# Latent attention: the context's values of all sequences made between cross and causal attention and kept in DRAM

### What is the reference?

```python
x = x + _L0_attn_ref(_layernorm(x))                       # 16 heads of 8, "genetic fitness" softmax
x = x + _L0_xattn_ref(_layernorm(x), ctx, ctx)            # cross attention, 16 heads, rotary
x = x + _L0_ffn_ref(_layernorm(x))                        # gated, quantised by one global maximum
x = x + _L1_attn_ref(_layernorm(x))                       # causal attention, 16 heads
x = x + _L1_xattn_ref(ctx, _layernorm(x), mask, ...)      # latent attention
x = x + _L1_ffn_ref(_layernorm(x))                        # quantised to a 6-bit grid

def _L1_xattn_ref(x, latents, mask, ...):                 # x is the context here
    x = layer_norm(x, ln_x_w, ln_x_b)
    latents = layer_norm(latents, ln_l_w, ln_l_b)
    q = latents @ Wq                                      # 128 x 512, 8 heads of 64
    kv = jnp.concatenate([x, latents], axis=1) @ Wkv      # (128 + 128) x 1024
    k, v = jnp.split(kv, 2, axis=-1)
    q, k = l2norm(q) * q_scale, l2norm(k) * k_scale       # per head
    sim = where(full_mask, q @ k.T * 8, max_neg)
    out = (softmax(sim) @ v).reshape(b, m, 512)
    return layer_norm(out @ Wo, ln_o_w, ln_o_b)
```

### What was edited?

The context's moments are taken on VectorE in the first attention (units 16 to 31), all sixteen square roots at once on GpSimd, which then normalises `ctx` in place during cross attention. TensorE turns it four sequences at a time in units 29 to 32, and ScalarE writes it back into `ctx` with the norm's weight and bias. Sixteen value products (`ctx_value`) are spread over the end of cross attention, the hidden layer and the first units of causal attention, where four of them stand in the place of matmuls that nothing reads. ScalarE copies each into one of four buffers (the two halves of the two `va`, by then free), and it is stored to `ctx_v` in DRAM. In the latent stage a DMA loads the values of one sequence into `va`, a turn of the loop ahead. The norm, the turn and the value product of the context leave the latent loop; its keys are made from `ctx` directly. The stores of the output are issued up to four turns later. What is left out of the diff is of the same kind: counts of waits and removed calls.

```diff
--- before.py
+++ after.py
...
@@ -178,10 +182,13 @@
         loT = flat_l[:, 3072:3584].rearrange("p (c t) -> p c t", c=4)
         va = [t[:, :, :].rearrange("p b d -> p (b d)")[:, 0:2 * LH * (LD + 1)]
               .rearrange("p (f h e) -> p f h e", f=2, e=LD + 1) for t in (xnT, ghat)]
-        lcT, cn = xcT, gfT
-        cst = many(2, "cst", [128, 6])
-        cmv = many(2, "cmv", [128, 2])
-        crs = many(2, "crs", [128, 2])
+        lcT = xcT
+        cst = sb("cst", [128, 6])
+        cmv = sb("cmv", [128, B, 2])
+        crs = sb("crs", [128, B, 2])
+
+        ctx_v = nc.dram_tensor("ctx_v", (B, 128, LH * (LD + 1)), fp32, kind="Internal").ap()
+        vout = [va[i][:, f, :, :] for i in range(2) for f in range(2)]
         lmx = many(2, "lmx", [128, 4])
         lmm = many(2, "lmm", [128, 128], bf16)
         lmT = many(2, "lmT", [128, T], bf16)
@@ -261,9 +268,20 @@
             sp.dma_start(lwq[:, :], l_wq).then_inc(s_("in_l"), 16)
             sp.dma_start(lwkv[:, :], l_wkv).then_inc(s_("in_l"), 16)
             sp.dma_start(lwo[:, :, :], l_wo.rearrange("(c p) d -> p c d", p=128)).then_inc(s_("in_l"), 16)
-            for b in range(B):
-                sp_until.wait_ge("m_out", b + 1)
-                sp.dma_start(out[b], x_res[:, b, :]).then_inc(s_("stored"), 16)
+            sp_until.wait_ge("va_clear", 2)
+            for n in range(B):
+                sp_until.wait_ge("v_out", n + 1)
+                sp.dma_start(ctx_v[n], vout[n % 4].rearrange("p h e -> p (h e)")).then_inc(s_(f"v_stored{n % 4}"), 16)
+            for k in range(4):
+                sp.wait_ge(s_(f"v_stored{k}"), 16 * B // 4)
+            for n in range(B + 4):
+                if n < B:
+                    sp_until.wait_ge("l_pv", 2 * (n - 1))
+                    sp.dma_start(va[n % 2][:, 0, :, :].rearrange("p h e -> p (h e)"), ctx_v[n]).then_inc(s_(f"v_in{n % 2}"), 16)
+                b = n - 4
+                if b >= 0:
+                    sp_until.wait_ge("m_out", b + 1)
+                    sp.dma_start(out[b], x_res[:, b, :]).then_inc(s_("stored"), 16)
             sp.wait_ge(s_("stored"), 16 * B)
 
         IN_A, IN_B, IN_W, IN_C, IN_L = 5 * 16, 3 * 16, 6 * 16, 2 * 16, 8 * 16
@@ -478,8 +496,28 @@
                 pe_until.wait_ge(ph + "_oT", c + 1)
                 put(OB[:, 2 * T:3 * T], oT[c % 2][:, :], SQ[w]).then_inc(s_(ph + "_wo"), 1)
 
+            def ctx_turn(g):
+
+                if g < 2:
+                    pe_until.wait_ge(("x_vz", "x_rope")[g], B)
+                pe_until.wait_ge("v_cn", 4 * g + 4)
+                pe_until.wait_ge("v_cT", g - 1)
+                for k in range(4):
+                    last = transpose(M[g % 2][:, k * T:(k + 1) * T], ctx[:, 4 * g + k, :], ident[:, :])
+                last.then_inc(s_("v_T"), 1)
+
+            def ctx_value(n, bank):
+
+                if n == 0:
+                    pe.wait_ge(s_("in_l"), IN_L)
+                pe_until.wait_ge("v_cT", max(n // 4 + 1, min(3 + n, G)))
+                pe_until.wait_ge("v_out", n if n >= 12 else n - 1 if n < 5 else n)
+                put(bank, ctx[:, n, :], lwkv[:, INNER:]).then_inc(s_("v_v"), 1)
+
             def cross_attention(u):
 
+                if u == 33:
+                    ctx_value(0, M[0][:, :])
                 if u == -5:
                     pe.wait_ge(s_("in_c"), IN_C)
                 pair("x", u, False, (("a_T", NU), ("a_W", NU)))
@@ -518,6 +556,8 @@
                         put(M[0][:, 2 * T:3 * T], xcT[f % 2][:, 1, :], SQ["x0_v"]).then_inc(s_("x_v"), 1)
                 if 0 <= u + 1 < NU:
                     turn_max("x", u + 1, ("a_x", min((u + NU - 3) // 2, B)))
+                if 29 <= u < 29 + G:
+                    ctx_turn(u - 29)
 
             def whole_max(bank, col, ready, row, top, done):
                 pe_until.wait_ge(ready, 1)
@@ -526,14 +566,21 @@
                 put(bank[:, 128:129], ones[0:1, :], top_sb[:, :]).then_inc(s_(done), 1)
 
             def hidden_layer():
+                for n in range(1, 5):
+                    ctx_value(n, M[n % 2][:, :])
                 whole_max(M[2], sc[:, 4:5], "b_amax", "b_arow", "b_atop", "b_gmax")
+                pe_until.wait_ge("b_scales", 1)
+                ctx_value(5, M[2][:, :])
                 for g in range(G):
                     pe_until.wait_ge("b_xq", g + 1)
                     pe_until.wait_ge("b_xqT", g)
+                    if g == 0:
+                        pe_until.wait_ge("v_out", 5)
                     wide = M[0][:, :].bitcast(bf16)
                     for k in range(4):
                         last = transpose(wide[:, k * T:(k + 1) * T], xqb[g % 2][:, k, :], identb[:, :])
                     last.then_inc(s_("b_T"), 1)
+                    ctx_value(6 + g, M[2][:, :])
                     pe_until.wait_ge("b_xqT", g + 1)
                     for c in range(CH):
                         m = LAST if c == CH - 1 else 128
@@ -543,19 +590,23 @@
                             pe_until.wait_ge("x_P", NU)
                         put(BB[2 * c][0:m, :], wguT[:, c, 0:m], xqT[:, :])
                         put(BB[2 * c + 1][0:m, :], wguT[:, CH + c, 0:m], xqT[:, :]).then_inc(s_("b_gu"), 1)
+                for n in (10, 11):
+                    ctx_value(n, M[2][:, :])
+                pe_until.wait_ge("v_out", 12)
                 whole_max(M[2], sc[:, 6:7], "b_hmax", "b_hrow", "b_htop", "b_hgmax")
 
             def causal_attention():
-                pe.wait_ge(s_("in_l"), IN_L)
                 pe_until.wait_ge("c_scale", 1)
                 for u in range(-7, NU + 4):
                     if u < 0 and u % 2:
-                        unread(3)
+                        ctx_value(12 + (u + 7) // 2, OB[:, :])
                     pair("d", u, True, (("b_h", G * CH), ("b_h", G * CH)))
                     if 0 <= u < NU:
                         shift("d", u)
                     if u % 2 == 0:
                         c = (u - 2) // 2
+                        if c == 0:
+                            pe_until.wait_ge("v_out", B)
                         if 0 <= c < B:
                             pv("d", c)
                     else:
@@ -629,7 +680,8 @@
                 if c == 0:
                     pe_until.wait_ge("va_clear", 2)
                 pe_until.wait_ge("l_P", 2 * (2 * c + v + 1))
-                pe_until.wait_ge("l_va", 2 * c + 2)
+                pe_until.wait_ge("l_va", c + 1)
+                pe.wait_ge(s_(f"v_in{c % 2}"), 16 * (c // 2 + 1))
                 pe_until.wait_ge("l_o", 2 * c + v)
                 for a in range(2):
                     h = 4 * v + 2 * k + a
@@ -647,9 +699,7 @@
 
             def l_in(t):
                 pe_until.wait_ge("d_ln", t + 1)
-                pe_until.wait_ge("l_cn", t + 1)
-                transpose(M[1][:, 0:T], xn_all[:, t, :], ident[:, :])
-                transpose(M[1][:, T:2 * T], cn[t % 2][:, :], ident[:, :]).then_inc(s_("l_in"), 1)
+                transpose(M[1][:, 0:T], xn_all[:, t, :], ident[:, :]).then_inc(s_("l_in"), 1)
 
             def first_latent(u):
 
@@ -657,19 +707,16 @@
                     pe_until.wait_ge("c_down", B)
                     l_in(0)
                 if u == 28:
-                    pe_until.wait_ge("l_lcT", 2)
+                    pe_until.wait_ge("l_lcT", 1)
                     pe_until.wait_ge("d_qkz", 2 * B)
                     put(M[0][:, :], lcT[0][:, 0, :], lwq[:, :]).then_inc(s_("l_qk"), 1)
                     put(M[1][:, :], lcT[0][:, 0, :], lwkv[:, 0:INNER]).then_inc(s_("l_qk"), 1)
                 if u == 29:
                     pe_until.wait_ge("l_sq", 1)
-                    put(M[0][:, :], lcT[0][:, 1, :], lwkv[:, 0:INNER]).then_inc(s_("l_qk"), 1)
+                    put(M[0][:, :], ctx[:, 0, :], lwkv[:, 0:INNER]).then_inc(s_("l_qk"), 1)
                 if u == 30:
                     pe_until.wait_ge("l_sq", 2)
                     put(M[1][:, :], lcT[0][:, 0, :], lwkv[:, INNER:]).then_inc(s_("l_v"), 1)
-                if u == 31:
-                    pe_until.wait_ge("l_sq", 3)
-                    put(M[0][:, :], lcT[0][:, 1, :], lwkv[:, INNER:]).then_inc(s_("l_v"), 1)
                 if u == 33:
                     pe_until.wait_ge("l_va", 1)
                     pe_until.wait_ge("l_qkn", 1)
...
@@ -744,7 +791,7 @@
                         l_shift(c, 0)
                     if nxt:
                         pe_until.wait_ge("l_sq", 3 * n + 1)
-                        put(M[0][:, :], lcT[n % 2][:, 1, :], lwkv[:, 0:INNER]).then_inc(s_("l_qk"), 1)
+                        put(M[0][:, :], ctx[:, n, :], lwkv[:, 0:INNER]).then_inc(s_("l_qk"), 1)
                         pe_until.wait_ge("l_sq", 3 * n + 2)
                         put(M[1][:, :], lcT[n % 2][:, 0, :], lwkv[:, INNER:]).then_inc(s_("l_v"), 1)
                     if c == B - 1:
@@ -763,9 +810,7 @@
                         l_pv(c, 0, 0)
                         l_pv(c, 0, 1)
                     if nxt:
```

(111 more changed lines are left out.)

### What did one profiled run look like?

The page is one execution under the profiler, slowest core; times in us unless marked ns, Lnnn a source line. Parts: engine busy times, 40 slices in busy tenths (PEclk is TensorE's granted clock), DMA queues, the critical chain, the costliest instruction groups (busy, mean ns, idle before and its releaser), DMA issues.

```text
span 775.1 us, 21780 instructions
## 1 busy us (share of the span) xinstructions
PE 697.6 (90%) x8604; PEld 460.6 (59%) x8604; DVE 590.6 (76%) x1454; ACT 416.6 (54%) x884; POOL 313.2 (40%) x513
## 2 busy tenths in 40 slices
PE   4799999988999985669999988999999999999995
PEld 4356665556666653236666645766666666666673
DVE  7757999986999985888787654577777777777765
ACT  2465656533444432537777764665666565656630
POOL 5236666654445542323545202233333333333230
PEclk9989999999999996579999999999999999999998
DMA  8200000000000000000000000000000000000000
GB/s 262 71 2 3 3 3 3 2 2 2 2 3 2 3 2 1 1 1 3 3 3 3 3 2 2 1 3 6 5 5 5 5 4 5 6 4 5 5 8 8
DMA packets 8648, 8.86 MB, mean 11 GB/s; under 512 B 1186, under 2 KB 7266, under 8 KB 8420
## 3 DMA queue, kind: packets, MB, share of 16 engines
q1 hardware_dynamic: 8548, 7.47, 3.1%
HBM read 6.42 MB, written 1.05 MB: 10 GB/s over the span
## 4 chain that ended last, share of the span: by engine, by line
PE 62%; DVE 28%; issue 5%; ACT 2%; POOL 2%; DMA 0%; SPq 0%; ACTq 0%; POOLq 0%; DVEq 0%
PE M L278 17%; PE sA L278 16%; PE OB L278 15%; PE sB L278 8%; DVE mx L1472 6%; DVE big L1442 4%; PE M L645 3%; DVE rden L1406 2%; DVE xn_all L1314 2%; DVE mm_hl L1479 2%; DVE fitr L1460 2%; PE M L722 1%; DVE big L1544 1%; DVE hmax L1547 1%; DVE mm_hl L1480 1%
## 5 line engine op out<-in xcount | busy, mean ns | idle before, releaser
L1472 DVE TENSOR_REDUCE mx<-sA 128x8 f32<-128x1024 f32 x64 | 78.0, 1219 | 17.1 <-PE sA L278 16.1
L882 ACT ACTIVATE probs<-sB 128x1024 f32<-128x1024 f32 x64 | 65.7, 1027 | 46.3 <-PE sB L278 45.2
L1104 POOL TENSOR_SCALAR rs<-mom 128x1 f32<-128x1 f32 (+1 forms) x100 | 19.4, 194 | 159.6 <-DVE mom L1311 154.0
L1239 POOL TENSOR_TENSOR big<-big,lr 128x512 f32<-128x512 f32 x48 | 48.7, 1043 | 70.2 <-ACT lr L1004 70.2
L278 PE MATMUL sB<-zz,qk 32*128 32x512 f32 x256 | 74.7, 657 | 0.0
L278 PE MATMUL sA<-zz,qk 32*128 32x512 f32 x256 | 74.6, 654 | 0.1
L278 PE MATMUL M<-lwkv,xcT 128*128 128x512 f32 x128 | 65.5, 613 | 0.0
L1108 POOL TENSOR_TENSOR rs<-rs,halves 128x1 f32<-128x1 f32 (+1 forms) x100 | 56.8, 568 | 8.3
L278 PE MATMUL OB<-probs,vz 128*32 128x128 f32 x1536 | 52.7, 278 | 3.4 <-DVE oT L1410 2.4
L864 ACT ACTIVATE probs<-big 128x1024 f32<-128x1024 f32 x32 | 33.7, 1054 | 35.6 <-DVE big L1442 35.6
L278 PE MATMUL OB<-probs,izero 128*32 128x128 f32 x1536 | 52.0, 277 | 0.0
(11 more groups left out here) (288 smaller groups left out, 1843.8 us busy)
## 6 DMA issues: line engine op xcount, KB each, us to landing
x_res<-x_dram SPq DMA_DIRECT2D x4, 256.0 KB, 4.0
wide_sb<-wide_in_dram SPq DMA_DIRECT2D x1, 1024.0 KB, 5.8
out_dram<-x_res SPq DMA_DIRECT2D x16, 64.0 KB, 1.5
lwkv<-l_wkv_dram SPq DMA_DIRECT2D x1, 512.0 KB
sqx_sb<-sq_x_dram SPq DMA_DIRECT2D x1, 384.0 KB, 6.5
rope_sb<-rope_in_dram SPq DMA_DIRECT2D x1, 320.0 KB, 9.0
sqd_sb<-sq_d_dram SPq DMA_DIRECT2D x1, 256.0 KB
lwq<-l_wq_dram SPq DMA_DIRECT2D x1, 256.0 KB
```

What stands on the lines that cost most here:

```text
L882: a(half_of(probs_of(ph, c), u), sB[:, :].rearrange("p (h t) -> p h t", t=T), ACT.Exp, scale=SCALE)\
L1239: p.tensor_tensor(qkn[n % 2][:, k, :].rearrange("p (h e) -> p h e", e=LD), qkr[n % 2][:, k, :].rearrange("p (h e) -> p h e", e=LD), spanne ...
L1472: v.tensor_reduce(mx[hf][:, :], sA[:, :].rearrange("p (h t) -> p h t", t=T), AX.X, ALU.max)\
```

### How long did it take before?

| | |
|---|---|
| median of 3 runs | 771.44 us (769.99 to 771.79) |
| the profiled execution | 776.83 us, its span 775.1 us |
| busy, share of the span | PE 90%, PEld 59%, DVE 76%, ACT 54%, POOL 40% |
| chain that ended last | PE 62%, DVE 28%, issue 5%, ACT 2%, POOL 2% |
| 100 to 200 us (first attention) | PE 91.64, DVE 85.22, ACT 47.02, POOL 59.02 us busy, clock 0.97 |
| 200 to 300 us (mostly cross attention) | PE 93.29, DVE 88.26, ACT 40.01, POOL 43.71, clock 0.97 |
| 300 to 320 us (passage, hidden layer) | PE 10.48, DVE 14.03, ACT 7.82, POOL 11.15, clock 0.54 |
| 550 to 600 us (latent stage) | PE 48.74, DVE 38.02, ACT 30.84, POOL 17.88, clock 1.00 |

### Did it help?

The kernel needs nearly the same time, 0.48% more.

The changed kernel took 775.23 us (median of 8 runs, 772.99 to 779.02), the kernel before 771.62 us (8 runs, 769.99 to 772.94). The ratio is 1.0048, 95% interval 1.0027 to 1.0069, so between 2.1 and 5.3 us were lost.

What follows compares the result with a forecast made beforehand. The prediction took the latent turns to be pinned by GpSimd's products, which hang on the key matmul, so little of the removed TensorE work is gained: 771.4 - 3 + 3 + 2.5 + 1, about 775 us, range 766 to 784.

Steps and rivals of the forecast that it cites:

- -3: Latent stage: 0.1 us a sequence, 1.5 us in all, plus 1.5 us where causal attention prepares the first sequence, are gained.
- +1: Passage ruled by VectorE: fifteen values fit in, cost some 2 us, and may give part back through a higher clock.
- 16 x 1.02 us are on offer, and most is not collected: Latent stage: removing value matmul (0.91 us) and transpose (0.11 us) seems to offer 16.3 us; only 0.1 us a sequence comes.
- The turns hang on the products, the quantised gate has the same look: Latent stage: TensorE's q and k turns await GpSimd's products, its gate work VectorE's quantiser; only 0.1 us earlier is possible.
- VectorE idles only 0.43 us, the statistics cost +3: First attention, second half: about 0.55 us of statistics sixteen times, against 0.43 us idle, cost 0.15 to 0.2 us each.
- +2.5 at the end of cross attention: Late cross attention, TensorE 93% busy: sixteen transposes of 0.11 to 0.15 us and a value matmul add 2.5 us.

### Why was the prediction right, and where it wasn't?

The forecast was 775 us (766 to 784), slower with a chance of 0.58; the kernel went from 771.6 to 775.2 us. The total was met, two of its four terms were not: -3 came out as about -1, and +1 as about nothing. That these two errors partly cancel is luck. The sizes found below, -1.0, +2.9, +2.8 and about 0, add up to 4.7 us, inside the 2.1 to 5.3 us of the result.

**The main cause: what was removed was not what held the latent stage, and what was added stood where VectorE was full.** Taking the context's norm, turn, value matmul and copy out of the kernel before, and adding nothing, gave 771.5 us against 772.5 (ratio 0.9993, 0.9978 to 1.0008), and the period of a sequence in the latent stage stayed 17.91 us. Adding nothing but the statistics on VectorE in the first attention gave 775.4 us (ratio 1.0036, 1.0016 to 1.0057). Cross attention took 2.8 us more where the clock was up, by the traces.

**"16 x 1.02 us are on offer, and most is not collected": right.** The prediction gave 0.1 us a sequence, the runs show 0.00: from the fourth set of GpSimd's products to the last it is the same 17.91 us a turn before and after. A value matmul put back without a reader, 1.08 us of work, also left it at 17.91.

**"The turns hang on the products, the quantised gate has the same look": right that both hold, with a link missed.** With three rounding operations (0.97 us) of the gate's quantiser left out, the changed kernel's period fell to 17.65 us, and the products held it there. With the products over half the heads it fell to 17.20, more than either pin read alone allowed, since these products also slow VectorE: three operations of the quantiser took 876, 600 and 363 ns beside GpSimd's work and 293, 314 and 226 ns with the shorter products. In the trace of the changed kernel each of the three ends at most 0.2 us after the GpSimd instruction that it ran beside. This matches the Trainium skill, page "SBUF — State Buffer", section "Who interferes with whom", by which GpSimd and some VectorE operations take a shared pair of ports as an exclusive lock and the later one waits. The prediction treated the two chains as independent; they are one knot, with GpSimd's 3.05 us of products at its centre.

**"VectorE idles only 0.43 us, the statistics cost +3": the size was met, the working was not.** Measured alone the statistics cost 2.9 us, with an interval of 1.2 to 4.4. The prediction took 0.15 to 0.2 us for each of sixteen. The traces show 0.25 us for two units (a unit is half a sequence), and this only five times, then once 0.13: 1.4 us. Two units gain 1.08 us of work. The gap of 0.43 us ahead of the product with `sB` shrinks by 0.29. And the normalising operation, which waited out the whole of a GpSimd operation beside it and took 1.13 us, now starts 0.6 us later relative to that operation and takes 0.59, giving back 0.54. 1.08 - 0.29 - 0.54 = 0.25 us, from 8.06 to 8.31. The rest of the 2.9 us isn't traced to the statistics. Part of it may be one step at the end of the first attention: at the full clock it takes 4.22 us with or without them, and where the clock was granted at 0.65 to 0.69 it takes 5.3 to 5.6 us with them and 4.9 without.

**"+2.5 at the end of cross attention, +1 in the passage": the first met its size with half of its cause missed, the second did not show.** None of this was measured in a kernel by itself, but ten profiles have the same marks:

| us between the same marks | without turns and values (4 profiles) | with them (6 profiles) |
|---|---|---|
| last product of the first attention to the last maximum before the hidden layer | 128.1, 129.4, 129.8, 132.2 | 130.9, 131.0, 131.0, 131.1, 132.4, 132.5 |
| from there to the first maximum of causal attention | 37.7, 37.9, 38.1, 38.1 | 36.7, 36.7, 37.4, 38.6, 38.8, 38.8 |
| near the end of causal attention, one maximum to the next, with the first latent's q and k between | 7.80 three times, 9.50 | 7.80 twice, 9.37, 9.38, 9.42, 9.49 |

In the first row the profile of 128.1 us and the first four of the changed kind had a full clock up to the last 10 us; the changed kernel's own took 2.8 us more (by the medians of the row, falls of the clock and all, it is 1.5). Half of the 2.8, 1.4 us, lies at the end, where the turns and the first values stand. The other 1.4 us comes earlier, over twelve pairs of units before any turn, and the prediction had put it at nothing: GpSimd normalises the context there, and VectorE's own normalising operation beside it takes 0.47 us instead of 0.34, so two units take 7.20 instead of 7.06 us. The kernel before:

```profile
243.88 1.22 DVE L1472 TENSOR_REDUCE mx<-sA 128x8 f32<-128x1024 f32 x1
...
250.37 0.34 DVE L1314 TENSOR_SCALAR xn_all<-x_res,mom,rs 128x128 f32<-128x128 f32 x1
...
250.94 1.22 DVE L1472 TENSOR_REDUCE mx<-sA 128x8 f32<-128x1024 f32 x1
```

The changed kernel:

```profile
241.68 1.22 DVE L1550 TENSOR_REDUCE mx<-sA 128x8 f32<-128x1024 f32 x1
...
247.76 0.80 POOL L1261 TENSOR_SCALAR ctx<-ctx,cmv,crs 128x128 f32<-128x128 f32 x1
...
248.17 0.47 DVE L1386 TENSOR_SCALAR xn_all<-x_res,mom,rs 128x128 f32<-128x128 f32 x1
...
248.88 1.21 DVE L1550 TENSOR_REDUCE mx<-sA 128x8 f32<-128x1024 f32 x1
```

In the passage the cost depends on the clock. From the last maximum before the hidden layer to the first maximum of its gate products it took 9.7 us in the four profiles without the values, at a clock of 0.50, 10.3 to 10.5 us in three profiles with them, at 0.83 or 0.84, and 9.14 us in the three others, at 1.00. The value matmul ahead of the first gate matmul took 2.04 us in the changed kernel's profile and 1.10 in one with the full clock.

**"-3 in the latent stage": wrong in size.** The removal alone gave 1.0 us, with an interval from 1.7 us gained to 0.6 us lost. Of this, 0.4 us show where the first sequence is prepared inside causal attention, 124.94 instead of 125.32 us between the same marks; 1.5 had been put there.

**What stays open.** The changed kernel without its statistics took 774.8 us, 0.4 us less than with them, though they cost 2.9 us when added to the kernel before. The two ratios, 1.0048 (1.0027 to 1.0069) with and 1.0031 (1.0007 to 1.0056) without, are too uncertain to say that anything is missing. The changed kernel scatters by 6 us and so does the one without its statistics, the kernel before by 3 and 4 us in its sets of 8 and 20 runs and by 6 and 9 us in two sets of 13, and one part of the scatter is the clock. In all ten profiles TensorE waits 2.12 or 2.13 us for the masks of the last causal units ahead of the first latent's q. In the changed kernel's profile the two matmuls after it took 1.10 and 1.02 us, in that with the shortened quantiser 2.04 and 1.81, at a granted clock of 0.50 to 0.55:

```profile
450.64 1.10 PE L296 MATMUL M<-lwq,xcT 128*128 128x512 f32 x2 [2.13 <-ACT zz L997]
451.57 1.02 PE L296 MATMUL M<-lwkv,xcT 128*128 128x512 f32 x2
```

```profile
450.13 2.04 PE L296 MATMUL M<-lwq,xcT 128*128 128x512 f32 x2 [2.13 <-ACT zz L997]
451.96 1.81 PE L296 MATMUL M<-lwkv,xcT 128*128 128x512 f32 x2
```

The same wait is followed by no loss in one execution and by one of 1.6 to 1.7 us in another (the last row of the table). The Trainium skill, "TensorE: Matmul & The Clock Gate", section "What's actually happening", says of the start of a kernel that the count of slow matmuls varies from run to run with the phase of the activity monitor; here such a variation shows in the middle of a kernel, in five of ten profiles, and whether the phase is the reason was not shown. Those five are all of the six profiles with the statistics but one, and none of the four without; that the statistics bring the fall about is not shown either.

### What carries over to other kernels?

- Before moving work off the engine with the longest busy time, look at the instruction behind it: if what it needs was ready only 0.1 us earlier, the removed time turns into a wait. Taking the work out, with nothing in its place, tells this in one experiment (here 0.9993) before its new home is built.
- Work added to an engine that is 85% busy is paid for in its idle time first; here 1.08 us of it took 0.29 us from a gap of 0.43, got 0.54 back from a shorter overlap with GpSimd, and left 0.25 us on the path.
- When VectorE operations in a chain run two or three times their usual duration, look at what GpSimd does at that moment. Here GpSimd's three products were the lever: halving their width took 15 us, the whole planned removal about 1.
- Work put on GpSimd because it has idle time can cost VectorE: the context's normalisation there lengthened a pair of units of cross attention from 7.06 to 7.20 us.
- Compare one stretch over several profiles before giving it a cost. The stretch with the turns took 132.2 us in the one profile of the kernel before and 130.9 in that of the changed one, the wrong way round, because the clock had fallen in the first.

### What did the runs show of the hardware that was not expected?

- One VectorE operation of 128x128 took 876 ns beside GpSimd's products and 293 ns away from them; a four-element one 600 and 314 ns. GpSimd's own product took 1043 ns before and 1044 after. An added operation can shorten another by shifting it within such an overlap: 1.13 to 0.59 us in the first attention.
- 4.3 MB of stores and 4.3 MB of loads through DRAM (each 260 KB, 2.0 to 2.8 us to land) ended no wait of the steady latent turns.
- A wait of 2.1 us of TensorE was followed by matmuls at about half the speed in five profiles and at the full speed in five.
